# Fewer TensorE signals in a fused macaron kernel, and first scores ahead of second scores

### What is the reference?

```python
# mixture of experts (top 2 of 8 experts, 256 rows each), twice
layer_w0 = jnp.einsum('EGCM,EMH->EGCH', expert_inputs, w0_kernel)     # M 128, H 688
layer_w1 = jnp.einsum('EGCM,EMH->EGCH', expert_inputs, w1_kernel)
hidden = jax.nn.gelu(layer_w0, approximate=True) * layer_w1
expert_outputs = jnp.einsum('EGCH,EHM->EGCM', hidden, wo_kernel)
# attention: 16 heads of 8 dimensions; keys and values are the queries
scores = jnp.einsum('hbqd,hbkd->hbqk', qh, kh) * scale
attn = jax.nn.softmax(scores, axis=-1)
out = jnp.einsum('hbqk,hbkd->hbqd', attn, vh)
```

### Which lines change?

Five things change. In the attention, first and second scores of a slot share one signal (`a_slot`) at the end of the second score; first scores of pieces past the first, and products except the last, lose theirs, and VectorE, ScalarE and the loads wait for the slot's signal instead. In each slot the first scores are issued ahead of the second score, where they came behind it. The first scores run up to 14 blocks ahead instead of 12, two a slot until then, and the transpose of a piece's maxima moves from slot 6 of the piece before it to slot 5. In the experts, only the first input transpose, the last two second products and the last two output transposes of a run keep a signal; the other waits are covered by signals that are left (`m_h`, which each slot of TensorE gives). For that the order moves: ScalarE does the gelu of a slot ahead of the copies, the copy to the store comes in the last slot of an expert instead of the second, and the output transpose on TensorE one slot later.

```diff
@@ experts_dve
                     dve.wait_ge(S["m_gl"], HP * n + i + 1)
-                    if hp == 0:
-
-                        dve.wait_ge(S["m_y%d" % (e % 2)], LEAD + E // 2 * n + e // 2)
@@ experts_act
             def turned(e):
-                act.wait_ge(S["m_xt"], E * n + e + 1)
+                if e == 0:
+                    act.wait_ge(S["m_xt"], n + 1)
                 act.copy(xeT[e % 2], PS[:, 0, 0:CAP]).then_inc(S["m_xeT"], 1)
             def across(e):
-                act.wait_ge(S["m_y%d" % (e % 2)], LEAD + E // 2 * n + e // 2 + 1)
-                if e >= 1 or not isinstance(n, int) or n > 0:
-                    act.wait_ge(S["m_yu"], E * n + e)
+                if e >= E - 2:
+                    act.wait_ge(S["m_y"], 2 * n + e - (E - 2) + 1)
+                if e == E - 1:
+                    act.wait_ge(S["m_yu"], 2 * n + 1)
                 act.copy(yT, Y[:, 0, 0:CAP]).then_inc(S["m_yt"], 1)
             def store(p, e):
-                act.wait_ge(S["m_yu"], E * n + e + 1)
+                if e >= E - 2:
+                    act.wait_ge(S["m_yu"], 2 * n + e - (E - 2) + 1)
...
-                    if hp == 0 and e >= 2:
-                        across(e - 2)
-                    if hp == 0 and e + 1 < E:
-                        turned(e + 1)
-                    if hp == 1 and e >= 2:
-                        store(p, e - 2)
+
                     act.wait_ge(S["m_h"], HP * n + i + 1)
...
                     ins.then_inc(S["m_gl"], 1)
+                    if hp == 0 and e >= 2:
+                        across(e - 2)
+                    if hp == 0 and e + 1 < E:
+                        turned(e + 1)
+                    if hp + 1 == NHP and e >= 2:
+                        store(p, e - 2)
@@ experts_pe: turn, second, back
-                mm.then_inc(S["m_xt"], 1)
+                if e == 0:
+                    mm.then_inc(S["m_xt"], 1)
-                mm.then_inc(S["m_y%d" % (e % 2)], 1)
+                if e >= E - 2:
+                    mm.then_inc(S["m_y"], 1)
-                mm.then_inc(S["m_yu"], 1)
+                if e >= E - 2:
+                    mm.then_inc(S["m_yu"], 1)
...
-                    if hp == 0 and e >= 2:
+                    if hp == 1 and e >= 2:
                         back(e - 2)
@@ load_xe
-            if e >= 2 or not isinstance(n, int) or n > 0:
-                sp.wait_ge(S["m_xt"], E * n + e - 1)
+            if e == 2:
+                sp.wait_ge(S["m_xt"], n + 1)
+            elif e > 2:
+                sp.wait_ge(S["m_h"], HP * n + (e - 3) * NHP + 1)
+            elif not isinstance(n, int) or n > 0:
+                sp.wait_ge(S["m_h"], HP * n + (e - 3) * NHP + 1)
@@ attention
         def scored(i):
-            return min(NS, i + PB + 4) if i >= 2 else PB + 2 * (i + 1)
+            return min(NS, i + PB + 6, PB + 2 * (i + 1))
+        def slot_of(j):
+            return next(i for i in range(NS) if scored(i) > j)
@@ attend_dve
             def values(c):
...
-                    dve.wait_ge(S["a_pv"], 2 * (NPC * n + c - 1))
+                    dve.wait_ge(S["a_slot"], NS * n + PB * (c - 1) + 3)
             def maxima(c, b):
-                dve.wait_ge(S["a_s1"], PB * (NPC * n + c) + b + 1)
+                if c == 0:
+                    dve.wait_ge(S["a_s1"], PB * n + b + 1)
+                else:
+                    dve.wait_ge(S["a_slot"], NS * n + slot_of(PB * c + b) + 1)
...
-                    dve.wait_ge(S["a_s2"], PB * (NPC * n + c - 1))
+                    dve.wait_ge(S["a_slot"], PB * (NPC * n + c - 1))
@@ attend_act
             def out(c, r):
-                act.wait_ge(S["a_pv"], 4 * (NC * n + c) + r + 1)
+                if 4 * c + r + 1 < NQ:
+                    act.wait_ge(S["a_slot"], NS * n + 4 * (4 * c + r) + 7)
+                else:
+                    act.wait_ge(S["a_pv"], n + 1)
...
-                act.wait_ge(S["a_s2"], NS * n + i + 1)
-                if c >= 1:
-                    act.wait_ge(S["a_pv"], 2 * (NPC * n + c - 1) + li // 4 + 1)
+                act.wait_ge(S["a_slot"], NS * n + i + 1)
@@ attend_pe
-                mm.then_inc(S["a_s1"], 1)
+                if c == 0:
+                    mm.then_inc(S["a_s1"], 1)
-                mm.then_inc(S["a_s2"], 1)
+                mm.then_inc(S["a_slot"], 1)
-                mm.then_inc(S["a_pv"], 1)
+                if c == NPC - 1 and r == 1:
+                    mm.then_inc(S["a_pv"], 1)
...
-                shifted(i)
                 for j in range(done, scored(i)):
                     scores(j // PB, j % PB)
                 done = scored(i)
+                shifted(i)
...
-                    if li == 6:
+                    if li == 5:
                         maxima(c + 1)
```

More of the change, by code:

```diff
@@ L1113, in attend_sp @@
                     if p + DEPTH < NPC:
-                        sp.wait_ge(S["a_s2"], PB * (NPC * n + p + 1))
+                        sp.wait_ge(S["a_slot"], PB * (NPC * n + p + 1))
                         load_kq(sp, n, p + DEPTH)
@@ L1947, in _ @@
         def _(sp):
-            for name in ("x_load", "lm_cp", "m_y0", "m_y1", "m_st"):
+            for name in ("x_load", "lm_cp", "m_st"):
                 sp.sem_inc(S[name], LEAD)
```

### Where does the old version spend its time?

How to read it: one execution, slowest core, us unless ns; L and a number is a source line. 1 busy time by engine, 2 the same in 40 slices (tenths; PEclk the granted TensorE clock), 3 DMA queues, 4 the chain that set the end, 5 groups by cost and what they waited for, 6 DMA issues and landing times.

```text
span 3012.2 us, 43709 instructions
## 1 busy us (share of the span) xinstructions
PE 2149.0 (71%) x13556; PEld 1598.1 (53%) x13556; DVE 1505.4 (50%) x4298; ACT 1243.5 (41%) x2624; POOL 706.2 (23%) x678
## 2 busy tenths in 40 slices
PE   2666561461875677996798789778877998958845
PEld 1444341351743545774576467557745775735734
DVE  4785573231365356455634743474456446435411
ACT  3665202331353344444444544354444445424311
POOL 2110002414032052134222222412252133022032
PEclk9767755785997889998999999889988999969977
DMA  7000000002111211211131113112321222121111
GB/s 219 1 0 0 1 0 4 24 17 63 33 40 40 55 56 40 69 55 48 41 82 45 38 48 91 44 27 63 77 56 35 67 58 55 46 63 45 35 51 33
DMA packets 228521, 140.49 MB, mean 47 GB/s; under 512 B 117073, under 2 KB 206284, under 8 KB 228306
## 3 DMA queue, kind: packets, MB, share of 16 engines
q1 hardware_dynamic: 173264, 84.55, 11.3%
q0 software_dynamic: 16928, 34.72, 4.1%
q10 hardware_dynamic: 38114, 18.53, 2.1%
HBM read 81.50 MB, written 57.15 MB: 46 GB/s over the span
## 4 chain that ended last, share of the span: by engine, by line
PE 45%; DVE 19%; issue 11%; POOL 11%; ACT 6%; DMA 4%; SPq 3%; ACTq 1%; DVEq 1%; POOLq 0%
PE PS L816 14%; PE PS L786 8%; POOL AR L669 5%; PE PS L1075 3%; POOL XE L658 2%; DVE small L320 2%; PE PS L1039 2%; PE PS L1056 2%; PE PS L1061 2%; PE PS L1227 2%; DVE AR L966 2%; PE PS L819 1%; DVE X L683 1%; ACT xn L350 1%; PE PS L777 1%
## 5 line engine op out<-in xcount | busy, mean ns | idle before, releaser
L816 PE MATMUL PS<-AR,W 128*128 128x256 f32 x2560 | 652.3, 403 | 8.1 <-DVE AR L717 4.7
L717 DVE TENSOR_TENSOR AR<-AR,PS 128x512 f32<-128x512 f32 (+1 forms) x384 | 229.1, 597 | 695.8 <-ACT AR L760 590.0
L816 PEld LDWEIGHTS PS<-AR,W 128*128 128x128 f32 x2560 | 498.6, 204 | 85.2 <-DVE AR L717 10.1
L966 DVE TENSOR_REDUCE AR<-PS 128x2 f32<-128x512 f32 x512 | 345.0, 690 | 255.8 <-PE PS L1039 248.8
L658 POOL DMA_INDIRECT XE<-xn,sidx x256 | 254.7, 995 | 861.8 <-issue 749.8
L1014 ACT ACTIVATE AR<-PS 128x512 f32<-128x512 f32 x512 | 299.0, 598 | 324.1 <-PE PS L1061 322.8
L786 PE MATMUL PS<-AR,WO 128*128 128x256 f32 (+1 forms) x1536 | 378.5, 388 | 0.0
L760 ACT ACTIVATE AR<-PS 128x512 f32<-128x512 f32 (+1 forms) x384 | 200.8, 525 | 419.3 <-PE PS L816 332.7
L669 POOL DMA_INDIRECT AR<-YE,gidx x256 | 257.0, 1004 | 412.1 <-DMA YE<-AR 268.1
L786 PEld LDWEIGHTS PS<-AR,WO 128*128 128x128 f32 (+1 forms) x1536 | 280.6, 190 | 76.6 <-issue 42.4
L1039 PE MATMUL PS<-AR 128*128 128x256 bf16 x1024 | 209.9, 291 | 104.7 <-DVE AR L966 102.7
(11 more groups left out here) (332 smaller groups left out, 2793.9 us busy)
## 6 DMA issues: line engine op xcount, KB each, us to landing
AR<-XE SPq DMA_DIRECT2D x128, 128.0 KB
YE<-AR ACTq DMA_DIRECT2D x128, 128.0 KB, 1.8
AR<-QD SPq DMA_DIRECT2D x384, 32.0 KB
QD<-AR SPq DMA_DIRECT2D x8, 768.0 KB, 5.4
AR<-KD SPq DMA_DIRECT2D x64, 96.0 KB
W<-in_L_ffn_w_kernel_dram SPq DMA_DIRECT2D x2, 2560.0 KB, 13.8
OD<-AR SPq DMA_DIRECT2D x128, 36.0 KB
X<-in_L_attn_dense_dram SPq DMA_DIRECT2D x8, 512.0 KB, 4.1
```

Of the source, the lines that this page charges most:

```text
L717: ins = dve.tensor_tensor(hf[:, cols], gl[i % 2][:, cols], H[:, 2 * (i % 2) + 1, cols], ALU.mult)
L816: mm = pe.matmul(H[:, b0, b * CAP:(b + 1) * CAP], w[:, e, hb * P:(hb + 1) * P], xeT[e % 2], start=True, stop=True)
L966: dve.tensor_reduce(mx[c % 2][:, :, b], score_bank(c, b).rearrange("p (h q) -> p h q", h=2), AX.X, ALU.max).then_inc(S["a_mx"], 1)
```

### What were the times without the change?

| what | value |
|---|---|
| median of 3 runs | 3011.53 us (3010.59 to 3014.89) |
| profiled execution, its own time | 3013.89 us, span 3012.2 us |
| granted TensorE clock, mean | 0.853 |
| TensorE matmuls busy | 2149.0 us (71%) |
| VectorE busy | 1505.4 us (50%) |
| ScalarE busy | 1243.5 us (41%) |
| GpSimd busy | 706.2 us (23%) |
| chain that ended last, largest lines | L816 14%, L786 8%, L669 5% |

### Did it help?

Slower: a run takes 1.3% more time than it did.

| | before | after |
|---|---|---|
| median | 3012.0 us (6 runs) | 3049.87 us (6 runs, 3046.17 to 3053.45) |
| ratio | | 1.0127, 95% interval 1.0113 to 1.0142 |
| profiled span | 3012.2 us | 3051.8 us |
| granted TensorE clock, mean | 0.853 | 0.840 |

One thing told ahead of the prediction has to be put right: an attention has 64 slots in 8 pieces of 8, not 32 in 4. The page has 512 exponentials, one a slot, in 8 attentions.

What follows compares the result with a forecast made beforehand. The prediction took TensorE to bound the expert stage and VectorE the attention; signals 0, experts -11, attention -15 and later maxima +18 us summed to -8 us, so 3004 us, range 2975 to 3030.

Steps and rivals of the forecast that it cites:

- VectorE sets the pace: it is busy 63.33 of 84 us.: Attention: VectorE was taken to bound it, busy 63.33 of 84 us, with TensorE waiting for the maxima and their parts.
- The removed signals give 0.: Whole kernel: signals were claimed to cost nothing visible, a signalled pair handing over after 0.22 us, so removing them gives 0.
- A maximum waits for the whole slot, about 0.45 us more: Attention: with the shared signal each maximum was to wait about 0.45 us more, the time of four matmuls.
- Which bites in the five slots with two scores, about 2.3 us in each of 8 attentions, +18 us: Attention: the later maximum was to cost only in the five slots with two scores, +18 us in all.
- Half of the experts' 22.8 us, -11 us: Expert stage: the new order was to remove half of TensorE's 22.8 us wait on the copy, -11 us.
- A third of the parts' wait, -15 us: Attention: moving the transposes of the maxima up one slot was to remove a third of the 45.2 us, -15 us.
- TensorE blocks on VectorE before it has fed ScalarE: Attention, slow side: 50 waits for the maximum each grow 0.45 us, 22 us more, gains fail, about 3052 us; slower 0.32.

### Why was the prediction wrong?

The prediction was 3004 us (2975 to 3030), a little faster; the kernel took 3049.87 us against 3012.0, ratio 1.0127.

**The main cause.** TensorE works an attention in 64 slots, in pieces of 8; in a slot it makes first scores, whose maximum VectorE takes, and a second score for the exponential. In the kernel after, first and second scores of a slot share one signal, given at the end of the second score, so that VectorE starts the maximum of a first score only after a second score that it does not need. First scores alternate between two PSUM banks, so a late maximum holds up the first score after next. With the first scores' own signals given back, and all else left as changed, the kernel took 3004.21 us (0.9977 of before); with nothing but that wait moved to the second score, in a kernel that has only the new order beside it, it took 3044.39 us (1.0103 of before), where the new order alone took 3008.27 (0.9992). The cause is needed for the loss, and by itself it brings some 34 of the 38 us.

**"VectorE sets the pace: it is busy 63.33 of 84 us."** The row of that attention has TensorE busy for longer, 66.36 us, so busy time alone does not say it. What the runs show is a loop of the two: a later start of VectorE's maximum delays TensorE's next first score.

**"The removed signals give 0."** Of the rows that it was read from, the first gives 0.12 us and the second 0.23 us from one weight load to the next; the 0.22 us after a signalled second score stand at the next one of that timeline (2014.66 to 2014.88 us). Nothing contradicts the 0, and nothing measured the price of a signal: where all signals of before were given and only the wait was late, the loss was some 34 us, and the kernel as changed, which has the same late wait, fewer signals, the longer lead and the experts' new order, was not faster than that one (1.0127 and 1.0103 of before). The Trainium skill, TensorE: Matmul & The Clock Gate, section "The cost: per-tile semaphore tail", gives 26.3 ns for each increment of tiles that run side by side, and says that a single one on the last matmul is sound. By that figure the 872 signals less (71 in each of 8 attentions, 19 in each of 16 expert stages) would be worth an estimated 22.9 us; no run here isolates that. The rule speaks of the side that signals; the price here was paid by the side that waits.

**"A maximum waits for the whole slot, about 0.45 us more": right.** In a slot with one score, VectorE starts 0.44 us after the first score where that has its own signal (2499.70 to 2500.14 us in the trace with own signals) and 0.88 us after it with the shared one (2526.44 to 2527.32 in the trace of the kernel after).

**"Which bites in the five slots with two scores, about 2.3 us in each of 8 attentions, +18 us": the step that failed.** The term measured 45 us and not 18: with the first scores' own signals given back the eight attentions took 863.9 us, with the shared one 908.7. It was mis-sized in two ways. First, in the opening, the first slots of an attention, the delay is a loop and not a sum: VectorE idles 0.94 us for the second score, TensorE then idles 0.79 us for VectorE, and a slot with two first scores lasts 2.23 us, where two such slots lasted 1.6 and 1.2 us with own signals. The first piece of the seventh attention went from 9.1 us before the change to 17.5 and that of the eighth from 15.5 to 20.8; in the second to sixth attention, with light work beside it, it moved by 0.3 us or less, and in the first it grew by 7.6 us, which the second piece gave back. Second, the later slots pay too, which the sum left out: in the middle of the seventh attention, at full clock, a piece took 10.4 us instead of 9.7 to 9.9, and in the second attention, with light work beside it, the fifth piece took 13.6 us at full clock with nothing but the late wait added, where it took 12.2. Giving own signals back to the 18 scores of the opening alone left the kernel at 3044.35 us, and the attentions at 899.9 us against 863.9 with all given back: some 36 us of the 45 lie in slots that the sum did not charge.

**"Half of the experts' 22.8 us, -11 us": not gained in the kernel as changed.** TensorE's wait for the copy ahead of the output transpose fell from 22.8 to 16.9 us, but the expert stages together took 1325.9 us after 1326.4. Two other profiles of the same expert code have 1320.1 and 1321.9 us, so a gain of some 6 us is possible and not settled.

**"A third of the parts' wait, -15 us": gained and given back.** TensorE's wait for the parts of the maxima fell by more (45.2 to 24.2 us), and so did its wait for the exponential (49.7 to 9.8 us), while its waits for the maximum grew from 102.7 to 157.5 us. It was not the earlier transpose of the maxima, as forecast, that moved the parts' wait: the new order alone, with the transpose where it was, brought it to 16.5 us and the waits for the maximum to 128.7 us, with no resolved difference in time. A wait taken away at one place came back at another.

**"TensorE blocks on VectorE before it has fed ScalarE", the way named to the slow side, at 3052 us.** The time was near by luck and the mechanism wrong: the order alone took 3008.27 us, no resolved difference.

**Not settled.** Why the kernel with own signals and all the rest of the change is 0.2% faster than before, by its profile in attentions (872.0 to 863.9 us) and experts (1326.4 to 1320.1 us), was not taken apart: the same expert code took 1325.9 us in the kernel as changed. Nor was the part of the loss that the lower clock carries, told below. In the six attentions with light work beside them the growth goes from 0.5 us (the fifth, granted clock 0.87 before and after) to 5.8 us (the third, 0.90 before and 0.82 after).

### What carries over to other kernels?

Before two signals are merged into the later one, ask for each waiter how much later it starts, and whether what it holds (a bank, a buffer) is what the signalling engine needs next: if so, the delay goes around the loop and every pass pays for it. A signal to an engine in such a loop should be given as early as its data stand; merging the signals that ScalarE and the loads wait for cost nothing that the runs resolve: they stayed merged in the kernel of 3004.21 us. And charge such a delay to every iteration whose slack it exceeds, not only to the crowded ones, reading that slack from a timeline of the quiet iterations.

### What did the runs show of the hardware?

The lost turns cost TensorE its clock as well. The first 16 us of the seventh attention in two halves, of the kernel after (the granted clock is the number behind POOL's bracket):

```profile
2502.30:2510.30 8.00, 5.76 (x46) 3.27 (x44) 4.07 (x8) 3.25 (x6) 6.17 (x7) 0.88 0.22 74
2510.30:2518.30 8.00, 6.38 (x36) 3.03 (x37) 3.27 (x5) 1.78 (x3) 6.17 (x7) 0.50 0.16 44
```

and with the first scores' own signals:

```profile
2476.60:2484.60 8.00, 7.21 (x77) 4.92 (x74) 7.16 (x12) 4.89 (x8) 6.17 (x7) 1.00 0.22 73
2484.60:2492.60 8.00, 7.11 (x82) 5.09 (x75) 5.60 (x13) 3.67 (x7) 6.17 (x7) 1.00 0.32 94
```

After a stretch of slots with the waits shown above (0.79 and 0.19 us in each) the clock fell to its lower level, 1.2 GHz, and stayed there through the second half, in which a slot with two scores took 2.86 us where it had taken 2.23 at 2.4 GHz; with own signals both halves stand at 1.00, 2.4 GHz, as they do in the kernel before. The Trainium skill, TensorE: Matmul & The Clock Gate, section "A second HAM failure mode: psum-queue depth-cycling", tells of a kernel that cycles through PSUM banks and whose short idle times between groups of matmuls let the clock swing between the two levels. This trace agrees, with the fall to 0.50; here the idle times are waits for the maximum on VectorE, which holds the bank.

More busy time of TensorE is not always more work or a lower clock. Two middle pieces of the seventh attention, at full clock in both kernels with the same 197 matmuls, before and then after:

```profile
2504.10:2523.70 19.60, 17.17 (x197) 12.51 (x196) 13.93 (x29) 10.28 (x21) 10.57 (x11) 1.00 0.38 103
```

```profile
2530.20:2551.00 20.80, 18.24 (x197) 12.14 (x196) 13.66 (x29) 10.45 (x21) 3.14 (x4) 1.00 0.28 71
```

Busy time rose by 1.07 us of the 1.20, though every matmul ran at the same clock: in the timelines above a pair ahead of a wait is booked to its own end (0.38 to 0.41 us), while pairs in a row overlap (one starts every 0.22 us). So the 48 us more of busy TensorE in the attentions (651.6 to 699.7 us) are in part waiting and in part the lower clock, which the runs do not separate, and the table of waits alone understates the loss: TensorE's three waits of the attention (maximum, parts, exponential) together even fell, from 197.6 to 191.5 us.
